# A fused transformer kernel on Trainium2: expert rows gathered through records, two loop tiles loaded ahead of the barrier, 16 expert tiles in the batch lists in place of 24

## The chip, the cores and the metric

The kernel runs on one core of one Trainium2 chip. The metric is device time in microseconds (us) of one execution. The engines are TensorE (PE, with its weight loads as PEld), VectorE (DVE), ScalarE (ACT) and GpSimd (POOL); SyncE (SP) issues most of the DMAs.

## The reference, cut to what matters

The input is x, 4 batches of 1024 tokens of 256 numbers. Two layers follow; each attention and each feed-forward is wrapped in a modulated layer norm and a gate.

```python
# layer 0
h = layernorm(x) * (1 + ca) + sa
x = x + ga * attention0(h)             # one head, softmax over the queries, causal
h = layernorm(x) * (1 + cb) + sb
x = x + gb * fp4_ffn(h)                # 704 wide, operands rounded to FP4 in blocks of 16
# layer 1
h = layernorm(x) * (1 + ca) + sa
x = x + ga * shaped_attention(h)       # 16 heads: beta * att + alpha * I - gamma * mean so far
h = layernorm(x) * (1 + cb) + sb       # (modulation of its own)
u = h + attention(layernorm(h))        # 16 heads, causal, Wq, Wk, Wv, Wp with biases
m = layernorm(u)                       # gains ln2_g, ln2_b: the rows that go to the experts
logits = m @ gate_W + gate_b           # 8 experts
top_v, top_i = top_k(logits, 2);  w = softmax(top_v)
y = sum over the 2 experts e of w_e * (gelu(m @ W1[e] + b1[e]) @ W2[e] + b2[e])    # 1024 wide
x = x + gb * (u + y)
```

Each of the 4096 tokens goes to 2 of the 8 experts, so 8192 expert rows are computed. They are packed by expert into tiles of 128 slots; with the part-filled ones there are at most 71 tiles.

## The kernel before

**Stages.** The batches pass one behind the other through layer 0, the first attention of layer 1, the second attention, and the routing; the work of neighbouring batches overlaps. The two attentions run in 32 groups, eight for each batch (four of each kind): `maxima` (scores once, for the row maximum on DVE), `score` (scores again, transposed, and ACT's exponentials `er`), `product` (times the values `vg`). Beside the attention stand *lanes* of other work: the FP4 layer (`round_d` on POOL and DVE rounds an operand), the layer norms (`root_l`, `root_c` on POOL), the values of a group (`values` on POOL, writing `vg`), and at a batch's end projection, `ln5` (the rows m), `gate`, `top2`, `count` (L2371, L2372: how many tokens chose each expert so far, as matmuls of `v`), `route` (the slot of each token) and `send`.

**Sends.** `send(b, t)` on POOL scatters, for each of eight row tiles t and both choices, 128 rows of 1 KB into the buffer `xs_d` (L1342) and 128 records of 20 B into `mt_d` (L1343), both by the slot numbers `slot_i`. A record holds the weight of the choice and the number of the token. `slot_i` and the buffers of rows are reused, so the next `top2` or `lng` waits for the sends of an older batch. After the last batch's counts, `pad` scatters zeros behind the last used slot of each expert (L1350).

**Expert tiles.** One tile takes its row tile `xg` and its record `mt_in` from the two buffers by plain loads on SP (`x_get`), its expert's weights `w1c` (1 MB, `w1_in`, also SP), turns `xg` on TensorE (L2376) and copies it on ACT, multiplies by `w1c` in 32 matmuls (`up`, L2382), applies gelu on ACT, multiplies by the resident `W2s` in 16 accumulating pairs (`down`, L2389), scales on DVE (`gain`, then `yout`, L1995), and adds the 128 rows to `acc_d` by the token numbers in the record: `put` on POOL, an indirect DMA that accumulates (L1354). Each put waits until the put before it has landed. There are two copies of `xg`, `w1c`, `yo`, and eight of `mt_in`.

The first `EARLY` = 24 tiles are full tiles made of records of batches 0 to 2 alone; they stand in the lists beside batch 3's second attention. When the lists of all engines are done there is a barrier (`batches_end`), and the `LATE` = 47 other tiles run in a loop: their tables are read from registers, with `x_next` and `w1_next` on SP, `turn_x` and so on in step, and `put_late` on POOL. The loop's first loads are issued behind the barrier.

**What sets the order.** A planner (`Flow`) builds each engine's list ahead of time. Every step is a *job* with an engine, an estimated cost, a lag and the jobs it follows. Lanes are sequences of jobs; at each point the planner takes, among the heads of all lanes, by start time and by urgency: the length of the chain behind a job, with each lane's costs multiplied by an entry of `WEIGHTS`. `REACH` and `TURN` are further numbers in that choice; `TURN["pe"]` and `TURN["act"]` are how much urgency it takes to change the kind of operands on TensorE (bf16 or f32) or the table on ACT. On the chip each engine executes its list strictly in order, with waits on semaphores. The order of these lists thus decides what a wait holds up.

## Time and profile before

| | |
|---|---|
| median of 3 runs | 2962.23 us (2960.75 to 2965.35) |
| the profiled execution | 2963.17 us, of which the span of the profile is 2961.0 |
| granted TensorE clock, mean over the span | 0.928 of full speed |
| PE busy | 2524.9 us, 85% |
| DVE busy | 1738.5 us, 59% |
| ACT busy | 1284.0 us, 43% |
| POOL busy | 798.1 us, 27% |
| DMA | 249 MB moved, a mean of 84 GB/s |

A busy share is an average over the whole span. The view of busy time by stretch gives it for one stage, with the count of instructions in brackets; the granted clock there is a share of full speed. In the view of single instructions in order of time, the bracket behind a row is the time for which that engine had been idle just before, and what ended the wait: an engine and its tile, a DMA, an engine's own queue (PEq, DVEq, POOLq), or "issue", where nothing that the profile shows was waited for.

### The profile page before, as it was taken

What the parts mean: (1) busy time and instruction counts of PE and PEld (TensorE: products, weight loads), DVE (VectorE), ACT (ScalarE), POOL (GpSimd) and SP (SyncE); (2) the same over time, 40 slices, a digit from 0 to 9 for tenths busy, and PEclk for the clock granted to TensorE, in tenths of its full rate; (3) what the DMA queues carried; (4) which work ended last, traced back from release to release, by engine and by line L of the source; (5) the groups of instructions that cost most, each with busy time, mean ns of one, the idle gap of its engine ahead of it and who ended that gap; (6) DMA issues with size and microseconds to landing.
All of it is one profiled execution on the core that took longest, in us unless ns stands there. A gap on an engine that the chain in (4) does not pass through costs nothing.

```text
span 2961.0 us, 47754 instructions
## 1 busy us (share of the span) xinstructions
PE 2524.9 (85%) x15323; PEld 1533.2 (52%) x15324; DVE 1738.5 (59%) x3352; ACT 1284.0 (43%) x2961; POOL 798.1 (27%) x906
## 2 busy tenths in 40 slices
PE   5757899788999978899999589999578899699997
PEld 2435444354444435444454354444233578589996
DVE  5457456687665688666565776777446436233332
ACT  1212445445645544365544335554345573133332
POOL 2023311243311127331020741232420014512221
PEclk8879899899999989999999799999879999899998
DMA  8000501014311103232020032232053445466665
GB/s 214 0 0 2 158 22 23 1 62 140 87 23 40 36 12 100 58 108 74 23 64 2 28 110 43 81 91 48 26 192 73 142 131 151 108 192 180 183 184 152
DMA packets 189698, 249.04 MB, mean 84 GB/s; under 512 B 51242, under 2 KB 149354, under 8 KB 189290
## 3 DMA queue, kind: packets, MB, share of 16 engines
q1 hardware_dynamic: 173758, 227.44, 26.0%
q0 software_dynamic: 15728, 18.92, 3.7%
q8 instruction: 115, 1.88, 0.3%
q14 instruction: 97, 0.79, 0.1%
HBM read 167.04 MB, written 82.67 MB: 84 GB/s over the span
## 4 chain that ended last, share of the span: by engine, by line
PE 53%; issue 16%; DVE 12%; POOLq 7%; POOL 5%; DMA 3%; DVEq 2%; ACT 2%; SPq 1%; ACTq 0%
PE ps L2382 8%; PE ps L2389 7%; PE ps L2360 7%; DVE mcol L2026 6%; PE ps L2342 5%; PE ps L2312 5%; PE ps L2179 4%; PE ps L2208 4%; PE ps L2188 2%; POOL xs_d L1342 2%; PE ps L2224 2%; POOL mt_d L1343 2%; PE ps L2236 2%; PE ps L2256 1%; PE ps L2315 1%
## 5 line engine op out<-in xcount | busy, mean ns | idle before, releaser
L1523 ACT ACTIVATE er<-ps 128x512 f32<-128x512 f32 (+3 forms) x1536 | 659.9, 494 | 575.4 <-PE ps L2346 276.6
L2026 DVE TENSOR_REDUCE mcol<-ps 128x1 f32<-128x768 f32 (+6 forms) x704 | 692.9, 1026 | 239.8 <-PE ps L2315 230.3
L2342 PE MATMUL ps<-qs,ks 99*128 99x512 bf16 (+3 forms) x1536 | 430.5, 338 | 41.7 <-ACT er L1523 21.8
L2312 PE MATMUL ps<-ks,qs 96*128 96x512 bf16 (+3 forms) x1536 | 395.8, 340 | 81.5 <-DVE mcol L2026 62.6
L2360 PE MATMUL ps<-er,vg 128*32 128x512 f32 (+3 forms) x3072 | 330.8, 509 | 17.2 <-POOLq L1287 14.4
L2382 PE MATMUL ps<-xgT,w1c 128*128 128x128 f32 x2272 | 272.2, 279 | 19.9 <-DVE yo L1995 16.0
L2382 PEld LDWEIGHTS ps<-xgT,w1c 128*128 128x128 f32 x2272 | 265.3, 195 | 22.6 <-issue 20.8
L2342 PEld LDWEIGHTS ps<-qs,ks 99*128 99x128 bf16 x1536 | 146.4, 99 | 244.4 <-ACT er L1523 137.5
L2389 PE MATMUL ps<-W2s,midT 128*128 x1136 | 259.9, 382 | 9.8 <-ACT midT L1551 4.2
L2312 PEld LDWEIGHTS ps<-ks,qs 96*128 96x128 bf16 x1536 | 124.7, 100 | 275.4 <-DVE mcol L2026 175.1
L1354 POOL DMA_INDIRECT acc_d<-yo,mt_in x71 | 109.8, 1547 | 469.4 <-DVE yo L1998 446.2
L2389 PEld LDWEIGHTS ps<-W2s,midT 128*128 128x128 f32 x1136 | 211.6, 191 | 40.3 <-issue 13.9
L2315 PE MATMUL ps<-mask_q,identb 128*128 128x128 bf16 x1024 | 217.7, 227 | 0.0
L2346 PE MATMUL ps<-mask_k,identb 128*128 128x128 bf16 x1024 | 208.6, 223 | 0.0
L1995 DVE TENSOR_TENSOR yo<-ps,b2s 128x256 f32<-128x256 f32 x71 | 30.2, 425 | 252.4 <-PE ps L2389 214.1
L2236 PE MATMUL ps<-w_gate_up,hT 128*128 128x512 f32 (+1 forms) x512 | 168.3, 482 | 5.5 <-ACT hT L1433 2.2
L1579 ACT ACTIVATE midT<-ps,b1c 128x128 f32<-128x128 f32 x376 | 107.5, 369 | 104.2 <-PE ps L2382 104.2
L2315 PEld LDWEIGHTS ps<-mask_q,identb 128*128 128x128 bf16 x1024 | 102.9, 101 | 77.4 <-issue 17.3
L2236 PEld LDWEIGHTS ps<-w_gate_up,hT 128*128 128x128 f32 x512 | 94.0, 198 | 80.8 <-issue 72.5
L2360 PEld LDWEIGHTS ps<-er,vg 128*32 128x32 f32 x3072 | 63.7, 109 | 124.7 <-issue 74.8
L2208 PE MATMUL ps<-qT,kT 128*128 128x512 f32 x256 | 120.7, 616 | 0.1
L1990 DVE SCALAR_TENSOR_TENSOR share<-gb,mt_in,share 128x256 f32<-128x256 f32 x213 | 103.2, 485 | 16.3 <-issue 0.4
(314 smaller groups left out, 3552.0 us busy)
## 6 DMA issues: line engine op xcount, KB each, us to landing
w1c<-in_W SPq DMA_DIRECT2D x71, 1024.0 KB
parts_d<-split_p SPq DMA_DIRECT2D x64, 384.0 KB, 2.6
qs<-parts_d SPq DMA_DIRECT2D x64, 384.0 KB, 5.6
ks<-parts_d SPq DMA_DIRECT2D x64, 384.0 KB, 6.9
parts_d<-split_p SPq DMA_DIRECT2D x64, 256.0 KB, 2.8
xg<-xs_d SPq DMA_DIRECT2D x71, 128.0 KB
parts_d<-split_p SPq DMA_DIRECT2D x64, 128.0 KB, 2.8
W2s<-in_W SPq DMA_DIRECT2D x8, 1024.0 KB, 10.9
```

What stands on the lines that cost most here:

```text
L1523: act.activation(er[:, piece % ER, off:], ps[:, bank, off:], ACT.Exp, scale=SCALE1).then_inc(s_read["act"], 1)
L2026: dve.reduce_max(units, part, AX.X, negate=True).then_inc(s_read["dve"], 1)
L2179: mm = pe.matmul(ps[:, bank], w[:, c, c0:c0 + P], src[:, c, half * BANK:(half + 1) * BANK], start=(c == 0), stop=(c == KC - 1))
L2208: mm = pe.matmul(ps[:, bank + half], kT[:, c, j * P:(j + 1) * P], qT[:, c, half * BANK:(half + 1) * BANK], start=(c == 0), stop=(c == KC - 1))
L2236: mm = pe.matmul(bank2(bank)[:, lo:hi], hT[:, c, t * P:(t + 1) * P], wgu[:, m, c, lo:hi], start=(c == 0), stop=(c == KC - 1))
L2312: mm = pe.matmul(part, qs[slot][0:STACK, half, hh, qt % 4 * P:(qt % 4 + 1) * P], ks[slot][0:STACK, lo // BANK, hh, 0:n], start=True, stop= ...
L2315: mm = pe.matmul(part[:, n - P:n], identb[:], mask_q[:], start=False, stop=True)
L2342: mm = pe.matmul(ps[:, bank, off:], ks[slot][0:STACK + NPART, kt // 4, hh, kt % 4 * P:(kt % 4 + 1) * P], qs[slot][0:STACK + NPART, qc, hh, ...
L2346: mm = pe.matmul(ps[:, bank, off:off + P], identb[:], mask_k[:], start=False, stop=True)
L2360: pe.matmul(ps[32 * hh:32 * hh + 32, YB, off:], vg[:, gg % 2, kt, hh], er[:, (n * HG + hh) % ER, off:], start=(kt == 0), stop=(kt == final ...
L2382: mm = pe.matmul(dst, w1c[:, k, c, rows_of], xgT[:, k, c * P:(c + 1) * P], start=(c == 0), stop=(c == KC - 1))
L2389: mm = pe.matmul(ps[:, bank, 0:D], midT[:, k, c], w[:, c], start=(c == 0), stop=(c == HC - 1))
```

## The change

1. **Rows are stored once and gathered.** The buffer `xs_d` goes. When a batch's `ln5` rows are done, SP stores them with one 1 MB DMA to `rows_d` in the order of the tokens (`rows_out`). POOL's `send` scatters the records alone: 16 indirect DMAs a batch in place of 32, and the 8 pads go. A tile loads its record on SP (`rec_in`, eight slots, up to six tiles ahead), and then POOL gathers its 128 rows from `rows_d` by the token numbers in the record (`fetch`, an indirect DMA into `xg`). Unused slots hold the numbers of spare rows. Where `lng` waited for an older batch's last send, it now waits for that batch's `rows_out`.
2. **`EARLY` goes from 24 to 16**, so `LATE` from 47 to 55.
3. **The first two loop tiles are loaded ahead of the barrier.** Record, rows and `w1c` of tiles 16 and 17 are jobs in the lists (`rec_in`, `fetch`, `w1_in` with j of 16 and 17). In the loop, `fetch_late(i + 4)` stands in front of `put_late(i)` on POOL.
4. **The planner's numbers** `WEIGHTS`, `REACH` and `TURN["pe"]` are others.

The diff, cut to its core (waits that count 32 in place of 64, and smaller zero fills, are left out):

```diff
-EARLY = 24
+EARLY = 16
...
-        jobs.append(job("dve", "lng", n, i, cost=2.0, after=[("root_l", n, 2)] + [("send", n - 2, TT - 1)] * (n > 1)))
+        jobs.append(job("dve", "lng", n, i, cost=2.0, after=[("root_l", n, 2)] + [("rows_out", n - 2)] * (n > 1)))
...
+    jobs.append(job("sp", "rows_out", b, cost=0.8, lag=7.0, after=[("ln5", b, 3)]))
...
-        jobs.append(job("pool", "send", b, t, cost=5.2, lag=2.5, after=[("route", b)]))
+        jobs.append(job("pool", "send", b, t, cost=2.6, lag=2.5, after=[("route", b)]))
...
-        for e in range(NE):
-            jobs.append(job("pool", "pad", e, cost=1.1, lag=2.5, after=[("late_tiles",)]))
...
     def get(j):
-        after = [("consts_in",), ("early_tiles",)] + [("xturn", j - 2)] * (j > 1) + [("put", j - 8)] * (j > 7)
-        jobs.append(job("sp", "x_get", j, cost=0.2, lag=2.4, after=after))
+        after = [("consts_in",), ("early_tiles",), ("send", B - 2, TT - 1)] + [("put", j - 8)] * (j > 7)
+        after += [("late_tiles",), ("send", B - 1, TT - 1)] * (j >= EARLY)
+        jobs.append(job("sp", "rec_in", j, cost=0.2, lag=2.4, after=after))
+
+    def fetch(j):
+        jobs.append(job("pool", "fetch", j, cost=1.3, lag=3.0, after=[("rec_in", j), ("rows_out", B - 2 + (j >= EARLY))] + [("xturn", j - 2)] * (j > 1)))
...
-REACH = 0.08
+REACH = 0.2
-WEIGHTS = (0.8, 0.602, 1.576, 0.933, 1.25, 1.075, 0.446, 0.754)
-TURN = {"pe": 10.0, "act": 10.0}
+WEIGHTS = (1.2, 1.3, 1.496, 1.4, 1.75, 1.317, 0.211, 0.039)
+TURN = {"pe": 30.0, "act": 10.0}
...
-            def tile_in(row, k, slot):
-                sp.dma_start(xg[:, k], xs_d[bass.ds(row, P)]).then_inc(s_xg[k], 16)
-                sp.dma_start(mt_in[:, slot], mt_d[bass.ds(row, P)]).then_inc(s_xg[k], 16)
+            def tile_in(row, slot):
+                sp.dma_start(mt_in[:, slot], mt_d[bass.ds(row, P)]).then_inc(s_rec[slot], 16)
...
+            def rows_out(b):
+                sp.wait_ge(s_flat, 4 * b + 4)
+                if b == B - 1:
+                    sp.wait_ge(s_fill, 16 * FILLS)
+                sp.dma_start(rows_d[b * T:(b + 1) * T].rearrange("(t p) d -> p t d", p=P), h[b % 2][:]).then_inc(s_rows, 16)
...
             run("sp", sp_jobs)
             sp.wait_ge(s_bout, 16 * B)
-            sp.wait_ge(s_sent[B - 1], 64 * TT)
-            sp.wait_ge(s_pad, 16 * NE)
+            sp.wait_ge(s_sent[B - 1], 32 * TT)
+            sp.wait_ge(s_rows, 16 * B)
+            sp.wait_ge(s_tab, 2)
             batches_end(sp)
...
             def sp_step(i, half, n):
-                if not isinstance(i, int) or i + 1 < LATE:
-                    x_next(i + 1, n + 1)
-                w1_next(i, n)
-
-            x_next(0, 0)
+                if not isinstance(i, int) or i + 2 < LATE:
+                    x_next(i + 2, n + 2)
+                if not isinstance(i, int) or i >= 2:
+                    w1_next(i, n)
...
                 for n in range(2):
                     to = bass.IndirectOffsetOnAxis(ap=slot_i[:, n, t:t + 1], axis=0)
-                    pool.indirect_dma_start(xs_d, to, h[b % 2][:, t], None).then_inc(s_sent[b], 16)
                     pool.indirect_dma_start(mt_d, to, mt[:, t, n], None).then_inc(s_sent[b], 16)
...
+            def fetch_x(k, slot):
+                pool.indirect_dma_start(xg[:, k], None, rows_d,
+                                        bass.IndirectOffsetOnAxis(ap=mt_in[:, slot, MW - 1:MW].bitcast(I32), axis=0)).then_inc(s_xg[k], 16)
...
+            def fetch_late(i):
+                if i >= 2:
+                    pool.wait_ge(s_tx, i - 1)
+                pool.wait_ge(s_rec[i % 8], 16 * ((EARLY + i) // 8 + 1))
+                fetch_x(i % 2, i % 8)
+
+            pool.wait_ge(s_rows, 16 * B)
+            for i in range(2, 4):
+                fetch_late(i)
             for i in range(LATE):
+                if i + 4 < LATE:
+                    fetch_late(i + 4)
                 put_late(i, i)
```

**How the lists move.** On POOL around the sends of batch 1, before: `L1342` and `L1343` are the two scatters of a send, `round_t` and `h_50` the rounding of the next batch's FP4 operand, `rstd` the root of its layer norm, `x<-x,tx` the addition of an attention group's result.

```order
L1343 DMA mt_d<-mt,slot_i 33920x5
L1342 DMA xs_d<-h_,slot_i 33920x256
L1343 DMA mt_d<-mt,slot_i 33920x5
L1310 TENSOR_TENSOR x<-x,tx 128x4x64
L1243 TENSOR_TENSOR round_t<-round_t,round_c 128x1024
L1245 TENSOR_TENSOR h_50<-round_t,sc 128x1024
L1342 DMA xs_d<-h_,slot_i 33920x256
L1343 DMA mt_d<-mt,slot_i 33920x5
L1342 DMA xs_d<-h_,slot_i 33920x256
L1343 DMA mt_d<-mt,slot_i 33920x5
L1207 TENSOR_TENSOR rstd<-mv,eps 128x8
L1209 TENSOR_TENSOR rstd<-rstd,mhalf 128x8
```

The same place on POOL now (`L1365` is the scatter of a record, `E` the mask of a group's values, `vg` the values):

```order
L1333 TENSOR_TENSOR x<-x,tx 128x4x64
L1258 TENSOR_TENSOR E<-E,downto 128x128 x2
L1365 DMA mt_d<-mt,slot_i 33920x5 x16
L1333 TENSOR_TENSOR x<-x,tx 128x4x64
L1307 TENSOR_TENSOR vg<-h,mod_g 128x4x16 x8
L1258 TENSOR_TENSOR E<-E,downto 128x128
L1333 TENSOR_TENSOR x<-x,tx 128x4x64
L1230 TENSOR_TENSOR rstd<-mv,eps 128x8
L1232 TENSOR_TENSOR rstd<-rstd,mhalf 128x8
L1266 TENSOR_TENSOR round_t<-round_t,round_c 128x1024
L1268 TENSOR_TENSOR h_50<-round_t,sc 128x1024
```

Before, the roundings and the root stood between the sends; now all 16 scatters stand in one row, ahead of the last additions of the group and of the root and the roundings.

On POOL at the end of the lists, before, from the last of batch 3's sends: `L1350` is a pad, `L1354` a put.

```order
L1342 DMA xs_d<-h_,slot_i 33920x256
L1343 DMA mt_d<-mt,slot_i 33920x5
L1348 MEMSET zrow 128x256
L1350 DMA xs_d<-zrow,v 33920x256
L1354 DMA acc_d<-yo,mt_in 8192x256
L1350 DMA xs_d<-zrow,v 33920x256 x3
L1354 DMA acc_d<-yo,mt_in 8192x256
L1350 DMA xs_d<-zrow,v 33920x256 x3
L1354 DMA acc_d<-yo,mt_in 8192x256
L1350 DMA xs_d<-zrow,v 33920x256
L1354 DMA acc_d<-yo,mt_in 8192x256 x53
```

And now, from the gather of tile 13 on (`L1368` is a gather, `L1382` a put):

```order
L1368 DMA xg<-rows_d,mt_in 128x256
L1365 DMA mt_d<-mt,slot_i 33920x5 x12
L1382 DMA acc_d<-yo,mt_in 4352x256
L1368 DMA xg<-rows_d,mt_in 128x256
L1365 DMA mt_d<-mt,slot_i 33920x5 x2
L1382 DMA acc_d<-yo,mt_in 4352x256
L1368 DMA xg<-rows_d,mt_in 128x256
L1365 DMA mt_d<-mt,slot_i 33920x5 x2
L1382 DMA acc_d<-yo,mt_in 4352x256 x3
L1368 DMA xg<-rows_d,mt_in 128x256
L1382 DMA acc_d<-yo,mt_in 4352x256
```

Sixteen scatters stand there in place of 32 and eight pads, and the gathers of tiles 14 and on have joined the puts in POOL's list. On TensorE, of the 24 early tiles 8 up and 9 down products stood behind the count of batch 3 (16 up, 15 down ahead of it); of the 16 there are now 6 up and 7 down behind it (10 up, 9 down ahead). The loop's first turn and products follow them in both.

## Rows read from the trace of the kernel before

**Rows 1.** Busy time of each engine, its share of the span, and instructions.

```profile
PE 2524.9 (85%) x15323; PEld 1533.2 (52%) x15324; DVE 1738.5 (59%) x3352; ACT 1284.0 (43%) x2961; POOL 798.1 (27%) x906
```

**Rows 2.** By stretch: us; busy PE, PEld, DVE, ACT, POOL; clock, DMA, GB/s.

```profile
1110.00:1200.00 90.00, 77.75 (x288) 47.81 (x286) 74.08 (x112) 31.60 (x57) 67.31 (x58) 0.93 0.34 111
1630.00:1680.00 50.00, 19.72 (x99) 10.91 (x98) 38.76 (x81) 9.36 (x20) 38.12 (x32) 0.62 0.10 32
2063.00:2131.00 68.00, 49.73 (x364) 19.49 (x361) 33.45 (x77) 33.12 (x79) 35.29 (x43) 0.90 0.10 33
2333.00:2491.40 158.40, 153.43 (x1057) 130.34 (x1056) 64.38 (x188) 94.08 (x218) 33.85 (x24) 0.98 0.47 136
2491.40:2597.60 106.20, 68.55 (x423) 61.28 (x421) 38.45 (x124) 22.27 (x74) 54.93 (x51) 0.86 0.46 129
2597.60:2936.20 338.60, 338.56 (x2331) 317.43 (x2332) 123.37 (x315) 124.20 (x421) 69.29 (x45) 0.99 0.65 178
```

**Rows 3.** Instructions in order of time: start us, us, engine, line [idle before <-releaser].

```profile
2491.38 0.33 PE L2371 MATMUL ps<-v,upto 128*128 128x64 f32 x2
...
2497.31 1.04 POOL L1342 DMA_INDIRECT xs_d<-h_,slot_i  x1 [2.87 <-DVEq L1895]
...
2518.76 0.38 PE L2376 MATMUL ps<-ident,xg 128*128 128x128 f32 x2
...
2526.63 0.38 PE L2376 MATMUL ps<-ident,xg 128*128 128x128 f32 x2
...
2537.03 0.96 POOL L1343 DMA_INDIRECT mt_d<-mt,slot_i  x1 [0.30 <-issue]
...
2549.44 3.75 PE L2382 MATMUL ps<-xgT,w1c 128*128 128x128 f32 x16 [13.39 <-DVE yo L1995]
...
2574.44 7.17 PE L2389 MATMUL ps<-W2s,midT 128*128 x32 [0.37 <-issue]
...
2589.28 0.17 DVE L1984 COPY b1c<-b_col 128x8 f32 x1 [6.33 <-POOLq L938]
...
2597.64 5.44 PE L2382 MATMUL ps<-xgT,w1c 128*128 128x128 f32 x32 [3.81 <-DMA w1c<-in_W]
```

**Rows 4.** POOL's groups: busy us, mean ns of one, idle time before, its releasers.

```profile
L1354 POOL DMA_INDIRECT acc_d<-yo,mt_in x71 | 109.8, 1547 | 469.4 <-DVE yo L1998 446.2 <-DMA acc_d<-yo,mt_in 22.1 <-issue 1.2
L1343 POOL DMA_INDIRECT mt_d<-mt,slot_i x64 | 62.3, 974 | 19.5 <-issue 19.5
```

**Rows 5.** The puts' line (L1354): time from issue to landing.

```profile
DMA to landing us min/median/max: 3.5/3.8/7.0
```

**Rows 6.** In order of time, DVE and POOL, ends of batches 1 and 2.

```profile
1638.71 1.22 DVE L1615 SCALAR_TENSOR_TENSOR round_t<-round_t,round_c 128x1024 f32<-128x1024 f32 x1
...
1650.32 0.65 DVE L1680 BATCH_NORM_AGGREGATE mv<-st 128x2 f32<-128x6 f32 x8
...
1647.95 3.02 POOL L1243 TENSOR_TENSOR round_t<-round_t,round_c 128x1024 f32<-128x1024 f32 x1 [1.17 <-issue]
...
1654.39 1.90 POOL L1342 DMA_INDIRECT xs_d<-h_,slot_i  x1 [0.82 <-issue]
...
1661.54 1.67 POOL L1209 TENSOR_TENSOR rstd<-rstd,mhalf 128x8 f32<-128x8 f32 x1 [1.21 <-issue]
...
2104.23 2.25 POOL L1284 TENSOR_TENSOR vg<-h_,mod_g 128x64 f32<-128x64 f32 x8 [2.24 <-issue]
```

**Rows 7.** In order of time, TensorE, from bf16 to f32 products and back.

```profile
1406.33 0.22 PE L2346 MATMUL ps<-mask_k,identb 128*128 128x128 bf16 x1
1406.39 0.49 PE L2312 MATMUL ps<-ks,qs 96*128 96x512 bf16 x2
...
1406.99 0.22 PE L2346 MATMUL ps<-mask_k,identb 128*128 128x128 bf16 x1
1407.14 1.06 PE L2360 MATMUL ps<-er,vg 128*32 128x512 f32 x8
```

**Rows 8.** ACT's table loads as a group, columns as in group 4.

```profile
L1523 ACT ACT_TABLE_LOAD x21 | 26.9, 1283 | 20.4 <-PE ps L2346 17.2 <-PE ps L2342 2.9
```

More of the change, by code:

```diff
@@ L318, in gain @@
     def gain(j):
-        jobs.append(job("dve", "gain", j, cost=2.1, after=[("x_get", j), ("consts_in",)] + [("yout", j - 2)] * (j > 1)))
+        jobs.append(job("dve", "gain", j, cost=2.1, after=[("fetch", j), ("consts_in",)] + [("yout", j - 2)] * (j > 1)))
+    for j in range(6):
+        get(j)
     for j in range(2):
-        get(j)
+        fetch(j)
         turn(j)
         weights(j)
+        columns(j)
+    fetch(2)
+    fetch(3)
     up(0)
@@ L899, in build @@
         s_sent = [sem(f"rows{b}_sent") for b in range(B)]
[L900 removed]
+        s_rows = sem("rows_stored")
+        s_rec = [sem(f"record{n}_in") for n in range(8)]
         s_xg = [sem("x0_in"), sem("x1_in")]
```

92 lines of the change are left out of this document (49 added, 43 removed).

## The prediction, made before the changed kernel ran

> **What bounds the kernel now.** I read the engines' totals first, then busy time by stretch, then single instructions in order of time where a stretch has idle TensorE, last the groups of POOL. TensorE is busy 85% of the span [rows 1] and is the bound wherever it has no gaps, so the question is where its gaps are and which of them the change closes. The loop over the late tiles has none: 338.56 of 338.6 us for 47 tiles [rows 2], 7.20 us each. The stretch in which batch 3's attention and the first early tiles run together is nearly full as well, 153.43 of 158.4 us. The gaps lie behind it and in three older stretches. From batch 3's count matmul at 2491.38 to the loop's first expert matmul at 2597.64, TensorE works 68.55 of 106.2 us [rows 2, 3]. Around the sends of batches 0, 1 and 2 it works 77.75 of 90, 19.72 of 50 and 49.73 of 68 us, and POOL is busy for 67, 38 and 35 us of these [rows 2].
>
> What POOL does there is issue scatters. Batch 3's 32 sends go from 2497.31 to 2537.99, one every 1.28 us (39.7 us from the first's start to the last's, 31 steps); pads and puts follow, and TensorE stands 13.39 us until the scaling of an earlier tile frees its bank; that scaling waited for a put that stood behind the sends [rows 3]. Of the 1.28 us POOL is busy 0.97 [rows 4].
>
> **The change, part by part.** The sum is made on the profiled execution, a span of 2961.0 us, and is a shift of it.
>
> *Tail behind the count.* Before, 8 up and 9 down products stand on TensorE behind the count; after, 6 and 7, as the order shows. A tile takes 7.20 us in the loop and 7.87 among the early ones (turn to turn, 2518.76 to 2526.63 [rows 3]); 6.5 tiles at 7.7 are 50 us. POOL now has 16 sends (20 us) in place of 32 sends and 8 pads (51 us), and 12 of the 16, 15 us, stand ahead of put 9 and of the gather of tile 14. Route ends 5.9 us behind the count (first send at 2497.31), so put 9 issues at about 21 and gather 14 at about 23 us behind the count; turn 14 would be due at 23 and gets its rows at about 26: a stall of 3 us. From the last down product's end at 2581.61 (the row at 2574.44 plus 7.17) to the loop's first up product 16.0 us pass now: the scaling and the last put, the barrier (DVE's first copy behind it starts at 2589.28), then the row load, the turn, and 3.81 us of waiting for the weights [rows 3]. Both loads are now ahead of the barrier. What stays is 7.7 us up to about 2589.3 and some 1.1 us for a turn and its copy (a turn takes 0.38 [rows 3]): 8.8 us. Together 50 + 3 + 9 = 62 against 106: minus 44.
>
> *Eight tiles go into the loop*: 8 at 7.20 us, plus 58. I take the loop's period as unchanged: POOL gets a gather per tile, by its nearest rows between 0.97 us (a plain scatter) and 1.55 us (the accumulating put) [rows 4], and has 69.29 busy of 338.6 us there [rows 2]. The gather of a tile is issued behind the put five tiles earlier, two steps ahead of its turn, and lands in about 4 us like a put (median 3.8 [rows 5]), so 7 us of slack cover it; without them each tile would wait up to that long.
>
> *Tiles that leave the stretch before the count*: 15 down products stand ahead of the count before, 9 after, so 6 tiles less, 6 at 7.4 = 44 us of TensorE. If TensorE were the only bound there, the count comes 44 us earlier; if the attention's own chain were, 0. With 97% busy it is near the first; I take minus 38, since the scores' waits for ACT then have less to hide behind. Tail in sum: -44 + 58 - 38 = **-24**, with ends -31 and +14.
>
> *Sends of batches 0 to 2.* Each loses 16 scatters, 20 us of POOL. Batch 1 is the clearest: its first rounding is ready on DVE at 1639.93 and POOL takes it at 1647.95; batch 2's moments are ready at 1650.97 and POOL's root takes them at 1661.54; each time sends stood ahead [rows 6]. In the new order all 16 sends lie ahead of these, beside attention that has other work. The first wait is 8 us, the second 10.6, and they lie partly in one another: I take -12, with ends 0 and -20 (the idle TensorE there is 30 us, of which DVE's own chain keeps a part). Batch 0: TensorE idle 12 us in 90; the order leaves the sends among the same work, so -6, ends 0 and -12. Batch 2: before, the values of its last group are made only at 2104.23, behind sends [rows 6], and TensorE idles; after, they stand ahead, but the sends stand close to the end of that group and hold its last addition by about 5 us. I take -4, ends +5 and -14.
>
> *What the planner's numbers move.* Counted over the whole orders, TensorE goes between bf16 and f32 jobs 684 times in place of 874, so 95 fewer steps from bf16 to f32. Such a step costs 0.09 us: the f32 product starts 0.15 us behind the bf16 mask, where a bf16 matmul starts 0.06 behind one [rows 7]. That is 9 us; TensorE is the bound in somewhat over half of the time, so -5, ends 0 and -9. ACT loads its tables 39 times in place of 47, at 1.283 us [rows 8]: 10 us of an engine that is 43% busy [rows 1]; I take 0, ends 0 and -10. By the Trainium skill, ScalarE: Activation LUTs, section Table sets: the hidden batching unit, a load is about 2.7 us; the saving would be 21 us by that, and the measured 1.283 decides. For the rest of the reordering no row gives a sign: 0, ends -15 and +15.
>
> *Parts at no cost:* the four stores of rows, 1 MB each on SP, while the DMA engines are a tenth to a third busy in the sends' stretches [rows 2]. Each waits for the last ln5, and behind it on SP stand maxima and stacks of a later group, some half a group of attention away. If that cover fails, each costs what SP waits, a few us.
>
> Sum: -24 - 12 - 6 - 4 - 5 = **-51 us**, a span of 2910 and an execution of 2912 (2963.17 stood 2.2 over its span). The median of the three runs was 0.9 under the profiled execution: **2911 us**.
>
> **The rivals.** *A, the filler was needed.* Without 6 tiles in it, the stretch before the count keeps its length, because the scores, exponentials and products of the last group set it. For it: ACT is 94.08 us busy of 158.4. Against it: TensorE is 97% busy [rows 2]. Tail +14 and the rest -27: 2949.
>
> *B, more is gained.* Tail and batch 1 at their good ends, and half of the way there in the others: about 2880. For it: idle TensorE also shows a lower granted clock, 0.62 in batch 1's stretch and 0.86 in the tail against 0.99 in the loop [rows 2], so closing a gap gains more than the gap.
>
> *C, slower: the gather binds the loop.* POOL's sequence per tile is gather, then put, and each put waits for the landing of the put before. If gathers and puts of this one queue in effect follow one another from issue to landing, a tile takes two landings and two gaps of 0.3: 8.2 us at the median of 3.8, and 9.6 if both land in 4.5, between the median and the longest of 7.0 [rows 5]. Over 55 tiles against 7.20 that is +55 and +132: 2966 and 3043. It decides from the point where POOL's cycle exceeds 7.20. A longer issue does the same: with 1.54 for the put and 0.6 of gaps, a gather over 5.1 us binds; the slowest scatter in these rows took 1.90 us, while DVE was busy [rows 6]. By the Trainium skill, SBUF — State Buffer, section SBUF: two separate sides, a DMA issued by GpSimd can take five times as long beside some VectorE copies, since its descriptors cannot be written meanwhile; with that on 1.54 us the gather would take 7.7, a tile 9.8 and the kernel about 3055. That rule speaks against moving the rows' load from SP to POOL; the trace has twofold at most, so it gets 0.02 of the chances below.
>
> *D, nothing:* POOL's sends were hidden and the reordering eats the rest, within 6 us of 2962.
>
> **How the numbers follow.** Forecast, 2885 to 2938, 0.62; A, 2938 to 2956, 0.17; B, under 2885, 0.09; C and other losses by the reordering, over 2968, 0.08; D 0.04. The range leaves out half of B, C, and the edge of A: 2878 to 2952. The errors of the terms, taken as independent (tail 20, batches 6, 9 and 9, steps 4, ACT 5, reorder 15), give 29, and 1.3 times that is the same width. A change of 0.2%, 6 us, is about what a measurement of this kernel can tell from none. Faster by more than that: forecast, A and B, 0.88; same 0.04; slower 0.08.
>
> **What would show it.** In the changed profile: the loop stays within 0.05 us of 7.20 a tile over 55 tiles, with TensorE full (if 8.2, C); the stretch from the count to the loop's first up product is 58 to 70 us; from the last down product to that up product 8 to 11; the count itself stands near 2426 (2491 - 38 - 27), where A would put it near 2464; around batch 1's sends TensorE idles under 20 us; POOL's busy time falls by 72 sends and pads (some 70 us) and rises by 71 gathers (69 to 110 us). The argument would be wrong if the count came early and the end did not, or if a stretch before 2060 that has no sends in it grew by over 15 us.

## The result: 2910.3 us, and the profile after

The changed kernel takes 2910.29 us (median of 4 runs, 2909.09 to 2910.93) against 2961.49 us for the kernel before beside it; the ratio is 0.9824, with a 95% interval of 0.9809 to 0.9840. Forecast were 2911 us. The profiled span went from 2961.0 to 2909.2 us: 51.8 us less, where the sum had said 51.

The totals of the engines after, as in [rows 1]:

```profile
PE 2519.1 (87%) x15323; PEld 1536.8 (53%) x15324; DVE 1740.9 (60%) x3350; ACT 1270.1 (44%) x2953; POOL 794.6 (27%) x904
```

TensorE has the same work and 46 us less idle time. POOL's busy time is nearly the same, as 71 gathers have come for 72 scatters and pads. Busy time by stretch, columns as in [rows 2]: the old place of batch 1's end, the stretch ahead of batch 3's count, the one from the count to the loop's first expert matmul, and 396 us of the loop:

```profile
1630.00:1680.00 50.00, 31.59 (x147) 17.93 (x146) 41.62 (x81) 18.20 (x35) 20.75 (x16) 0.83 0.00 1
2280.00:2422.20 142.20, 134.43 (x916) 104.71 (x915) 65.12 (x170) 81.05 (x188) 38.01 (x31) 0.93 0.45 134
2422.20:2488.00 65.80, 51.28 (x324) 46.28 (x322) 31.13 (x103) 17.21 (x56) 33.67 (x29) 0.92 0.51 127
2488.00:2884.00 396.00, 396.00 (x2728) 371.22 (x2729) 150.84 (x376) 145.78 (x494) 136.85 (x106) 1.00 0.64 176
```

The stretch behind the count was 106.2 us long with 37.7 us idle [rows 2]; it is 65.8 with 14.5. The loop has no gap: 55 tiles in 396.0 us, 7.20 us each, as before. The same stretch of the tail in order of time, which answers to [rows 3] (several engines; L2408 is the count, L1365 a record's scatter, L1382 a put, L2032 the scaling, L2413 a turn, L2419 up, L2426 down):

```profile
2422.18 0.33 PE L2408 MATMUL ps<-v,upto 128*128 128x64 f32 x2
...
2428.38 1.02 POOL L1365 DMA_INDIRECT mt_d<-mt,slot_i  x1 [1.78 <-DVEq L1934]
...
2440.44 0.42 DVE L2032 TENSOR_TENSOR yo<-ps,b2s 128x256 f32<-128x256 f32 x1 [0.86 <-issue]
...
2441.01 5.17 PE L2419 MATMUL ps<-xgT,w1c 128*128 128x128 f32 x32 [2.92 <-DVE yo L2032]
...
2443.92 1.60 POOL L1382 DMA_INDIRECT acc_d<-yo,mt_in  x1 [0.30 <-issue]
...
2469.77 7.17 PE L2426 MATMUL ps<-W2s,midT 128*128 x32 [0.37 <-issue]
...
2486.77 1.12 PE L2413 MATMUL ps<-ident,xg 128*128 128x128 f32 x4 [9.82 <-POOLq L954]
2487.97 5.58 PE L2419 MATMUL ps<-xgT,w1c 128*128 128x128 f32 x32
```

TensorE no longer stands 13.39 us in the middle of the sends; what stays is 2.92 us for a scaling and 9.82 us at the barrier. POOL's groups, as in [rows 4], and the landing of the gathers (the line of L1368), as in [rows 5]:

```profile
L1382 POOL DMA_INDIRECT acc_d<-yo,mt_in x71 | 112.8, 1588 | 329.2 <-DVE yo L2035 307.8 <-DMA acc_d<-yo,mt_in 15.7 <-PE ps L2419 4.2
L1368 POOL DMA_INDIRECT xg<-rows_d,mt_in x71 | 70.7, 996 | 77.4 <-DMA mt_in<-mt_d 46.6 <-issue 19.5 <-PE ps L2413 11.0
L1365 POOL DMA_INDIRECT mt_d<-mt,slot_i x64 | 63.3, 990 | 40.9 <-issue 20.7 <-DVEq L1934 20.1
...
DMA to landing us min/median/max: 2.7/4.4/6.1
```

A gather holds POOL for 1.00 us, close to the lower bound of 0.97 that the prediction had taken from a scatter, and lands in 4.4 us.

Where the 51.8 us went is read from marks that every version has: the end of the last product matmul of an attention group (96 of these matmuls belong to each group), the count of batch 3, the loop's first up product, and the end. All are us in the profiled executions:

| kernel | group 11 | 12 | 19 | 20 | 27 | 28 | 30 | count | first loop up | end |
|---|---|---|---|---|---|---|---|---|---|---|
| before | 1089.6 | 1275.6 | 1637.3 | 1803.7 | 2130.7 | 2250.5 | 2321.2 | 2491.4 | 2597.6 | 2961.0 |
| after | 1091.5 | 1268.7 | 1635.5 | 1802.8 | 2094.9 | 2222.5 | 2297.0 | 2422.2 | 2488.0 | 2909.2 |
| e1, old numbers | 1090.3 | 1265.8 | 1635.4 | 1800.5 | 2125.0 | 2244.0 | 2315.2 | 2451.2 | 2515.7 | 2937.5 |
| e2, new numbers alone | 1090.7 | 1276.0 | 1647.8 | 1818.1 | 2110.4 | 2248.4 | 2320.3 | 2468.5 | 2590.9 | 2955.1 |
| e5, sends twice | 1088.8 | 1281.5 | 1663.8 | 1831.4 | 2123.3 | 2268.9 | 2344.0 | 2462.5 | 2546.6 | 2968.7 |
| e9, sends moved | 1091.1 | 1261.2 | 1625.2 | 1793.2 | 2086.3 | 2205.0 | 2281.1 | 2398.4 | 2465.3 | 2887.2 |

Batch 0 ends between groups 11 and 12, batch 1 between 17 and 20, batch 2 between 26 and 28. The runs come from several chips: six of them have the same order up to group 27 (the changed kernel, e3, e4, e6, e8, e12), and their marks there lie between 2092.6 and 2096.9, so a difference of 4 us in a mark says little. Up to group 30 the change gains 24.2 us, from there to the count 45.0, behind the count 40.5; the loop gives back 58.1 (342.1 to 400.2 us, up to its last down product).

### The profile page after: what moved, and what is told of

Its sections match the earlier page's. It is cut to its first block, busy times and chain, and to the rows that moved or that the text cites. A ratio compares the mean times of both kernels' runs of the same rounds, so it can differ in the third digit from the quotient of the medians.

```text
span 2909.2 us, 47665 instructions
## 1 busy us (share of the span) xinstructions
PE 2519.1 (87%) x15323; PEld 1536.8 (53%) x15324; DVE 1740.9 (60%) x3350; ACT 1270.1 (44%) x2953; POOL 794.6 (27%) x904
## 4 chain that ended last, share of the span: by engine, by line
PE 51%; issue 16%; DVE 13%; POOLq 6%; DMA 5%; SPq 2%; POOL 2%; DVEq 2%; ACT 2%; ACTq 0%
PE ps L2419 7%; PE ps L2426 7%; PE ps L2349 7%; PE ps L2397 6%; DVE mcol L2063 6%; PE ps L2379 5%; PE ps L2216 4%; PE ps L2245 3%; PE ps L2273 2%; DMA ks<-parts_d 2%; PE ps L2225 2%; DMA acc_d<-yo,mt_in 1%; POOL mt_d L1365 1%; PE ps L2352 1%; PE ps L2261 1%
## 5 line engine op out<-in xcount | busy, mean ns | idle before, releaser
L2397 PE MATMUL ps<-er,vg 128*32 128x512 f32 (+3 forms) x3072 | 322.0, 510 | 1.1 <-POOLq L1310 0.6
L2419 PE MATMUL ps<-xgT,w1c 128*128 128x128 f32 x2272 | 275.1, 280 | 8.5 <-DVE yo L2032 6.0
L2419 PEld LDWEIGHTS ps<-xgT,w1c 128*128 128x128 f32 x2272 | 268.1, 197 | 10.4 <-issue 8.6
L2426 PE MATMUL ps<-W2s,midT 128*128 x1136 | 258.5, 381 | 1.2 <-issue 1.1
L2426 PEld LDWEIGHTS ps<-W2s,midT 128*128 128x128 f32 x1136 | 211.5, 191 | 28.4 <-issue 2.1
L1382 POOL DMA_INDIRECT acc_d<-yo,mt_in x71 | 112.8, 1588 | 329.2 <-DVE yo L2035 307.8
L1618 ACT ACTIVATE midT<-ps,b1c 128x128 f32<-128x128 f32 x440 | 125.9, 369 | 117.1 <-PE ps L2419 111.3
L2032 DVE TENSOR_TENSOR yo<-ps,b2s 128x256 f32<-128x256 f32 x71 | 30.2, 425 | 231.7 <-PE ps L2426 228.6
```

The costliest lines, as they stand in the source:

```text
L1618: mm = act.activation(midT[:, k, c], bank2(2 * k)[:, c * P:(c + 1) * P], ACT.Gelu, bias=b1c[:, k, c:c + 1])
L2397: pe.matmul(ps[32 * hh:32 * hh + 32, YB, off:], vg[:, gg % 2, kt, hh], er[:, (n * HG + hh) % ER, off:], start=(kt == 0), stop=(kt == final ...
L2419: mm = pe.matmul(dst, w1c[:, k, c, rows_of], xgT[:, k, c * P:(c + 1) * P], start=(c == 0), stop=(c == KC - 1))
L2426: mm = pe.matmul(ps[:, bank, 0:D], midT[:, k, c], w[:, c], start=(c == 0), stop=(c == HC - 1))
```

## The experiments

All runs stand against the kernel before on the same chip; it took 2966 to 2968 us on the chips of the experiments. The changed kernel's ratio, for comparison, is 0.9824, and 0.001 is 3 us.

| kernel | median us | ratio to before | 95% interval |
|---|---|---|---|
| e1, old numbers | 2939.95 | 0.9908 | 0.9894 to 0.9923 |
| e2, new numbers alone | 2959.01 | 0.9973 | 0.9962 to 0.9984 |
| e3, EARLY = 24 | 2915.06 | 0.9822 | 0.9808 to 0.9835 |
| e4, loads behind the barrier | 2912.87 | 0.9808 | 0.9795 to 0.9822 |
| e5, sends twice | 2970.81 | 1.0014 | 1.0004 to 1.0023 |
| e6, EARLY = 8 | 2934.50 | 0.9882 | 0.9867 to 0.9897 |
| e7, before with EARLY = 16 | 2968.19 | 0.9998 | 0.9987 to 1.0009 |
| e8, POOL's tail | 2909.48 | 0.9800 | 0.9786 to 0.9814 |
| e9, sends moved | 2897.64 | 0.9765 | 0.9747 to 0.9784 |
| e10, all mended | 2884.18 | 0.9719 | 0.9702 to 0.9736 |
| e11, old numbers, sends moved | 2936.64 | 0.9889 | 0.9870 to 0.9909 |
| e12, gather one step ahead | 2930.99 | 0.9874 | 0.9850 to 0.9898 |

**e1: the planner's numbers of before.**

```diff
-REACH = 0.2
-WEIGHTS = (1.2, 1.3, 1.496, 1.4, 1.75, 1.317, 0.211, 0.039)
-TURN = {"pe": 30.0, "act": 10.0}
+REACH = 0.08
+WEIGHTS = (0.8, 0.602, 1.576, 0.933, 1.25, 1.075, 0.446, 0.754)
+TURN = {"pe": 10.0, "act": 10.0}
```

> The changed kernel with the planner's WEIGHTS, REACH and TURN of the kernel before; scatters, gathers, early loads and the 16 early tiles as changed. Theory S (the gain ahead of the tiles, 25 us of the 69 by which the count of batch 3 comes earlier, is from POOL's halved scatters; the numbers are worth 5): 2915 us, 2905 to 2925. Rival N (the scatters were hidden, and the numbers made those 25): 2935 us or more, with the end of the product of group 27, which came 35.8 us earlier with the change, back near its old place.

Measured: 0.9908, which is 2935 us where the kernel before takes 2962, and 25 us over the changed kernel: rival N by the total. Group 27 ends at 2125.0, 5.7 us before its old time and not 35.8, and group 30 6.0 before it. With the old order, then, half the scatters are worth some 6 us ahead of the tiles. Another 10 us that e1 gives away lie behind group 30: from there to the end it takes 622.3 us, the changed kernel 612.2. The place on which the prediction had put 12 us is batch 1's end; POOL there in e1, in order of time (L1266 takes the rounding, L1232 the root, L1230 the step ahead of it), and a wait of TensorE (L2184 is a turn):

```profile
1643.64 2.34 POOL L1266 TENSOR_TENSOR round_t<-round_t,round_c 128x1024 f32<-128x1024 f32 x1 [1.39 <-issue]
...
1648.60 1.84 POOL L1232 TENSOR_TENSOR rstd<-rstd,mhalf 128x8 f32<-128x8 f32 x1
...
1664.53 0.20 POOL L1230 TENSOR_TENSOR rstd<-mv,eps 128x8 f32<-128x8 f32 x1 [5.43 <-DVEq L1720]
...
1670.52 1.97 PE L2184 MATMUL ps<-ident,v 128*128 128x128 f32 x8 [20.38 <-ACTq L1459]
```

and the stretch from group 19 to group 20, before and in e1:

```profile
1637.30:1803.70 166.40, 124.72 (x622) 71.00 (x623) 128.93 (x198) 63.93 (x121) 82.18 (x78) 0.87 0.22 68
```

```profile
1635.40:1800.50 165.10, 119.71 (x622) 68.47 (x623) 119.38 (x198) 63.67 (x121) 64.87 (x62) 0.89 0.20 58
```

The rounding is taken 4.3 us earlier than in [rows 6] and the root 12.9, as the prediction wanted. But POOL then waits 5.43 us for DVE's next statistics, while DVE works nearly without a gap from 1643.6 to 1664.4. ACT waits for the shift that follows this root and starts at 1668.37, and TensorE waits 20.38 us for ACT. TensorE is idle 45.4 us in the stretch, where it was 41.7. POOL had been late; DVE's list was the bound.

**e2: the new numbers alone, in the kernel before.** (The same three lines, the other way round.)

> The kernel before with the planner's new WEIGHTS, REACH and TURN and nothing else. Theory S: 2957 us, 2945 to 2967. Rival N: 2937 us or less. Behind batch 3's count there now stand 10 up and 11 down products in place of 8 and 9, in front of the same 32 sends and 8 pads.

Measured: 0.9973, 8 us under the kernel before, so S by the time. Within, it is neither: groups 19 to 27 take 462.6 us in place of 493.4, of which 25 us are idle time of TensorE (55.1 in place of 80.1) and the rest is work that now stands elsewhere; nearly all of it is given back around the sends. From group 11 to 19 it takes 9.4 us more, and from 27 to 28 18.2 more. Group 30 ends at 2320.3, 0.9 before its old time.

**e5: each record scattered twice, in the changed kernel's order** (and the waits count both).

```diff
                     pool.indirect_dma_start(mt_d, to, mt[:, t, n], None).then_inc(s_sent[b], 16)
+                    pool.indirect_dma_start(mt_e, to, mt[:, t, n], None).then_inc(s_sent[b], 16)
```

> The changed kernel, every list in the same order, but each record is scattered twice (the second time into a buffer that nobody reads), so POOL again issues 32 scatters a batch. Theory P (in this order POOL's scatters are on the path; the kernel before with the new numbers reached the product of group 30 23 us later than the changed kernel): that product comes 15 to 25 us later, and behind the count put 9 issues 18 us later and TensorE stands for it: 12 to 20 more; ratio to the changed kernel 1.009 to 1.015, a time about 40 us over it. Rival H (it is the planner's freedom, the cost of 2.6 in place of 5.2 that it was told, and not POOL's time): the product of group 30 within 8 us, and about 20 us over the changed kernel in all, from the tail alone.

Measured: 1.0014, 56 us over the changed kernel by the ratios, 59.5 by the spans: P, and more than it had said. Group 30 comes 47 us later and the tail behind the count takes 18.3 more. Busy time by stretch from group 11 to 12, 15 to 19 and 27 to 28, the changed kernel first and then e5:

```profile
1091.50:1268.70 177.20, 146.23 (x704) 85.53 (x705) 135.20 (x280) 66.86 (x133) 78.09 (x77) 0.90 0.19 55
1420.10:1635.50 215.40, 198.95 (x1272) 102.90 (x1268) 135.56 (x297) 103.11 (x236) 52.36 (x72) 0.96 0.15 35
...
2094.90:2222.50 127.60, 79.77 (x425) 39.71 (x425) 61.09 (x114) 46.67 (x94) 31.10 (x43) 0.73 0.45 141
```

```profile
1088.80:1281.50 192.70, 143.54 (x704) 83.21 (x704) 138.51 (x281) 66.56 (x133) 93.43 (x93) 0.88 0.17 50
1432.40:1663.80 231.40, 199.48 (x1271) 103.03 (x1268) 135.49 (x297) 103.09 (x236) 67.63 (x88) 0.93 0.14 33
...
2123.30:2268.90 145.60, 78.24 (x425) 38.83 (x425) 61.27 (x114) 46.53 (x94) 45.54 (x58) 0.72 0.40 124
```

The work is the same instruction for instruction but for 16 scatters a batch, and the idle time of TensorE grows from 31.0 to 49.2, from 16.4 to 31.9 and from 47.8 to 67.4 us: by 18.2, 15.5 and 19.6 us for 20 us of POOL each. In this order nearly every further microsecond of scatters at a batch's end is a microsecond of the kernel, at a POOL that is busy 27% of the span.

**e3 and e7: the number of early tiles, in the changed kernel and in the kernel before.** (`EARLY = 24` for 16, and `EARLY = 16` for 24.)

> The changed kernel with EARLY = 24 (47 loop tiles). All lists are the same up to the second half of batch 3's attention, and behind the count stand 6 up and 7 down products as with 16; so 8 tiles go from the loop (7.25 us each, 58 us) to the stretch ahead of the count, where TensorE has nearly no gaps. Theory T (a tile costs its TensorE time wherever it stands): minus 58 plus 8 tiles at 7.4 to 7.9 is plus 1 to plus 5: 2913 us, 2906 to 2920. Rival F (more filler closes gaps): 2900 or less. Rival B (24 was too many and 16 is itself a gain): 2925 or more.

> The kernel before with EARLY = 16 and nothing else. Lists are the same up to the second half of batch 3's attention. Behind the count stand 6 up and 7 down products, as in the changed kernel, but put 9 stands behind all 32 sends and three pads, 51 us behind the count and not 22. Theory T with POOL: the count comes 38 to 44 us earlier, the loop takes 58 us more, and the stretch from the count to the loop's first up product stays near 106, since TensorE waits for the scaling of tile 11, which waits for put 9: 2976 us, 2965 to 2986. Rival (the shorter stretch behind the count is due to the fewer tiles in it): that stretch falls to 85 or less, and 2955 or less.

Measured: 0.9822 against 0.9824, and 0.9998. T holds for e3: eight tiles cost the same in the loop and ahead of the count (count 61 us later, loop 57.2 us shorter, 65.6 us behind the count as against 65.8). e7 was to be 3 to 24 us slower than the kernel before, and is as fast: the count came 49.3 us earlier and not 38 to 44, and the stretch behind it is 97.1 us long, between theory and rival, with two tiles less in it. Between 16 and 24, the number of early tiles is by itself worth nothing in either kernel.

**e6: EARLY = 8.**

> The changed kernel with EARLY = 8 (63 loop tiles). No tile stands behind batch 3's count, so nothing covers route, 16 scatters, record, gather and barrier. Theory T: the 8 tiles cost 58 us more in the loop and 58 to 62 less ahead of it, and the stretch from the count to the loop's first up product, 65.8 us now with 14.5 of it idle, holds 30 to 40 us of idle time: 15 to 28 us over the changed kernel. Rival A (the tiles ahead of the count were needed as filler too: scores and exponentials of the last groups set that stretch): 35 us or more over it.

Measured: 0.9882, 17 us over the changed kernel (27 by the spans): T. Group 31 ends at 2362.2, with 16 early tiles at 2363.8. This says little on whether scores and exponentials need the tiles as filler, as only two tiles less stand ahead of the count here, 8 in place of 10, and one less ahead of group 31's end. Behind the count TensorE has 2.23 us of work in 46.3 us, 44 us idle where T had said 30 to 40:

```profile
2410.10:2456.40 46.30, 2.23 (x8) 1.64 (x8) 11.78 (x54) 0.38 (x2) 21.37 (x20) 0.50 0.20 58
```

**e4: the loads of the first two loop tiles behind the barrier again** (`rec_in`, `fetch` and `w1_in` of tiles 16 and 17 out of the lists, into the loop's start).

> The changed kernel with record, rows and weights of tiles 16 and 17 loaded behind the barrier. Lists are the same up to the second half of batch 3's attention; one tile more stands ahead of the count. From the last early down product to the loop's first up product 11.0 us pass in the changed kernel and 16.0 in the kernel before. Theory: record, gather and turn now follow one another behind the barrier, 16 to 21 us, so 5 to 10 us over the changed kernel. Rival (the barrier's own wait is all of it): within 3 us of it.

Measured: 0.9808, not distinguishable from 0.9824. The stretch from the last early down product to the loop's first up is 17.8 us, 6.7 longer, as the theory had it. But in e4's list one tile more stands ahead of the count, the count comes at the same time (2423.1), and count to first up is 65.9 us. The early loads save what they should at the barrier, but with them the list has one tile less ahead of the count, and net no gain of theirs shows: by the ratios e4 is 5 us under the changed kernel, with intervals that overlap.

**e8: the end of POOL's list.**

```diff
-            if eng is nc.sync:
+            if eng is nc.sync or eng is nc.gpsimd:
                 eng.sem_inc(s_batch, 1)
...
+POOL_LIST.remove(("put", (EARLY - 1,)))            # and put(EARLY - 1) right behind batches_end(pool)
+for late in (("fetch", (14,)), ("put", (9,))):
+    POOL_LIST.remove(late)
+    POOL_LIST.insert(POOL_LIST.index(("send", (B - 1, 1))) + 1, late)
```

> The changed kernel with three edits at the end of POOL's list: put 9 and the gather of tile 14 stand behind the second of batch 3's eight sends and not the sixth; put 15 stands behind the barrier; POOL signals the barrier without draining first (its drain took 5.41 us behind put 15). Theory: TensorE's 2.9 us of waiting for the scaling behind put 9 go, and the barrier opens when the last scaling is done, so from the last early down product to the loop's first up product 5 to 8 us pass in place of 11.0; 6 to 9 us under the changed kernel. Rival (the gather of tile 17, or the puts, are late anyway): within 2 us of it.

Measured: 0.9800, 7 us under by the ratios with intervals that overlap, so not settled by the time; by the trace one edit worked and one failed. From the last early down product to the loop's first up 3.5 us pass in place of 11.0. The moved put cost as much, so count to first up is 66.8 us as against 65.8 (in order of time, TensorE and POOL):

```profile
2436.51 5.44 PE L2425 MATMUL ps<-xgT,w1c 128*128 128x128 f32 x32 [2.92 <-DVE yo L2038]
...
2437.16 1.60 POOL L1387 DMA_INDIRECT acc_d<-yo,mt_in  x1 [8.46 <-DVE yo L2041]
...
2460.06 0.69 PE L2419 MATMUL ps<-ident,xg 128*128 128x128 f32 x2 [5.97 <-DMA xg<-rows_d,mt_in]
```

TensorE still waits 2.92 us for the scaling of tile 9, put or no put: DVE makes the table of the late tiles first, 2431 to 2440 in the changed kernel. POOL now waits 8.46 us for that scaling with twelve scatters and the gather of tile 15 queued behind, and TensorE then 5.97 us for that gather.

**e9: the scatters of batches 0 to 2 moved.** Here `moved` takes a job out of an engine's finished list and puts it behind another.

```diff
+for t in reversed(range(TT)):
+    moved("pool", ("send", (0, t)), ("values", (13,)))
+    moved("pool", ("send", (1, t)), ("values", (21,)) if t < 4 else ("hidden_d", (3, 4)))
+    moved("pool", ("send", (2, t)), ("values", (29,)))
```

> The changed kernel with the scatters of batches 0 to 2 moved down POOL's list to places where POOL waits 20 to 61 us in the changed kernel's trace (behind the values of group 13; behind those of group 21 and the next but four of the hidden roundings; behind those of group 29); all else in the same order. Theory P (in this order every scatter at a batch's end is on the path): the second 16 of a batch cost 18, 16 and 20 us of idle TensorE; the first 16 cost less, since some slack covers them: 8 to 15 for batch 0, 0 to 5 for batch 1 (POOL waited 5.5 us behind them), 7 for batch 2 (the last addition of group 27 starts 7.1 us behind its operand): 15 to 27 us under the changed kernel. Rival (the first 16 are covered): within 5 us of it.

Measured: 0.9765, 17 us under the changed kernel (22 by the spans; e9's profiled execution was the fastest of its five): P. What the first 16 scatters held up in the changed kernel is seen at batch 2's end (DVE and POOL in order of time; L1333 adds the group's result, L1713 takes the statistics of the sum):

```profile
2096.71 0.62 DVE L2093 TENSOR_TENSOR tx<-ps,rinv 128x64 f32<-128x64 f32 x4
...
2104.47 0.73 POOL L1333 TENSOR_TENSOR x<-x,tx 128x256 f32<-128x256 f32 x1
...
2106.28 1.40 DVE L1713 BATCH_NORM_STATS2 st<-x 128x6 f32<-128x256 f32 x4 [8.95 <-POOLq L1334]
```

The result is ready at 2097.3; POOL, busy with scatters, adds it at 2104.47, and DVE stands 8.95 us. By the marks, e9 gains 7.1 us from group 11 to 12 (batch 0) and 8.9 from 27 to 28 (batch 2); at batch 1, from group 12 to 20, its 2.1 us are within what the marks leave open. A further 7.9 us come between group 30 and the count, where no scatter was moved: the same work there ran at a lower granted clock in the changed kernel, which is told last.

**e10: as e9, and the tail mended after what e8 had shown.**

```diff
+moved("dve", ("late_tiles", ()), ("yout", (9,)))
+moved("pool", ("fetch", (14,)), ("send", (3, 1)))
+moved("pool", ("put", (9,)), ("send", (3, 1)))
+moved("pool", ("fetch", (15,)), ("send", (3, 5)))
+moved("pool", ("put", (10,)), ("send", (3, 5)))
+ORDER.order["pool"].remove(("put", (EARLY - 1,)))
```

> As e9, and at the end of the lists: the table of the late tiles (9 us on DVE) stands behind the scaling of tile 9 and not ahead of it, puts 9 and 10 and the gathers of tiles 14 and 15 stand behind the second and the sixth send, put 15 stands behind the barrier, and POOL signals the barrier without draining. Theory: TensorE's 2.9 us for the scaling of tile 9 go, and the 11.0 us from the last early down product to the loop's first up product become 3.5, as in e8, with no new wait for a gather: 9 to 11 us under e9, 25 to 38 under the changed kernel. Rival: the moved table holds tile 10's scaling or the scatters again, as the moved put did in e8: within 4 us of e9.

Measured: 0.9719, 31 us under the changed kernel and 14 under e9, the fastest of all. The time is the theory's, but the trace shows the rival's new wait too. By the spans e10 is only 3.5 under e9, whose profiled execution was 8.6 us under its median: the stretch behind the count went from 66.9 to 61.9 us, with 3.9 us at the barrier in place of 12.1, and one new wait of TensorE, 4.98 us for ACT's gelu, whose column copy stands behind the moved table on DVE.

**e11: the old numbers, with the scatters moved the same way.**

> The kernel of e1 (planner's numbers of before) with the scatters of batches 0 to 2 moved down POOL's list in the same way (behind the values of group 13, a late hidden rounding of batch 3, the values of group 29). Theory D (in the old order DVE's roundings and statistics set the batches' ends, and scatters are covered; halving them moved the product of group 30 by 6 us only): within 6 us of e1. Rival P (scatters are on the path in any order): 15 us or more under e1.

Measured: 0.9889 against e1's 0.9908: 6 us, with intervals that overlap; group 30 ends 3.2 us earlier, which is within what the marks leave open. D, at the edge of its range: in the old order the scatters are nearly all covered.

**e12: the loop's gathers one step ahead of their turn in place of two.**

```diff
-                if i + 4 < LATE:
-                    fetch_late(i + 4)
+                if i + 3 < LATE:
+                    fetch_late(i + 3)
```

> The changed kernel with the loop's gather issued one step ahead of its turn in place of two (three tiles ahead of the put, not four). In the changed kernel's loop a gather is issued 3.7 us ahead of the next turn (2707.09 against 2710.81) and lands 4.6 us after its issue (median). Theory L (what keeps the gather off the path is the lead, and its landing of 4.6 us would not fit in 3.7): each tile waits 0.6 to 0.9 us, 33 to 50 us over the changed kernel, TensorE with a gap before each turn. Rival (the landing counts as 3.8, like a put, as the prediction took it, and the queue gives nothing to wait for): within 8 us of it.

Measured: 0.9874, 15 us over the changed kernel; the loop takes 421.7 us in place of 400.2. The wait is the one that theory L named, and half of its size. In 416 us of e12's loop, the group of the turns (busy us and mean ns, then idle time and its releaser), one of them in order of time, and the landing of the gathers:

```profile
L2412 PE MATMUL ps<-ident,xg 128*128 128x128 f32 x106 | 21.7, 286 | 15.3 <-DMA xg<-rows_d,mt_in 15.2
```

```profile
2700.57 0.98 POOL L1368 DMA_INDIRECT xg<-rows_d,mt_in  x1 [0.30 <-issue]
...
2705.45 0.44 PE L2412 MATMUL ps<-ident,xg 128*128 128x128 f32 x2 [1.13 <-DMA xg<-rows_d,mt_in]
```

```profile
DMA to landing us min/median/max: 2.7/3.0/6.0
```

The median of 3.0 is not to be set against the 4.4 of the changed kernel: this trace records the landing of only 35 of the 71 gathers, those into one of the two copies of `xg`. Of the 17 waits of a turn for its rows, 15 are for the other copy, as the one shown: 4.9 us after the gather's issue. Of the 21.5 us that the loop takes longer, 15.2 are these waits. So the second step of lead is worth some 15 us in this loop, and the gather never was far from the path.

## Why the prediction was right, and where its working was not

**Tail.** Predicted -24 (-44 behind the count, +58 in the loop, -38 ahead of the count); measured -40.5, +58.1 and -45.0, in sum -27.4. The count was forecast near 2426 and came at 2422.2; count to first loop up 58 to 70, measured 65.8. The loop held its 7.20 us, so C is out: POOL waits some 4.4 us for the scaling in each tile, and e12 shows what would have had to be missing. A is out by the count itself, which came at 2422 where A had 2464; in e3 eight tiles more ahead of it cost 61 us, in e7 six less gave 49. Not all of the tail's gain is the tiles' and the scatters', though. From group 30 to the end the change gains 27.6 us, e1 with the old numbers 17.5, and e2 with the new numbers alone 5.0.

Three sizes inside were off. The barrier was put at 8.8 us and took 11.0: the sum had taken its 7.7 us from the old trace, in which the last put starts 2.5 us behind the last down product. Now it starts 4.6 behind it (2481.53 against 2476.94), because put 14 waited until put 13 had landed, 6.7 us after its issue; the put at that place before had landed after 3.7. Put 14 now, and the last put before:

```profile
2476.98 1.58 POOL L1382 DMA_INDIRECT acc_d<-yo,mt_in  x1 [4.59 <-DMA acc_d<-yo,mt_in]
```

```profile
2584.06 1.54 POOL L1354 DMA_INDIRECT acc_d<-yo,mt_in  x1 [2.99 <-DMA acc_d<-yo,mt_in]
```

The stall of 3 us behind the count was right in size (2.92) and wrong in cause: the prediction had the gather of tile 14 late behind the scatters, and it was the scaling of tile 9 behind the table on DVE. That gather was the next in line: it landed 2.9 us after its issue at 2445.83, and without the stall its turn, which ran at 2449.80, would have been due some 2 us before that landing (an estimate from these rows). And the -38 ahead of the count allowed 6 us for scores with less to hide behind, of which nothing was seen.

**Sends of batches 0 to 2: -22, and the planner's numbers: -5.** The sum of both is 27 and the trace shows 24.2 up to group 30, but not where the prediction had put it. TensorE's idle time between the marks, which is the length of a stretch less PE's busy time in it (us):

| kernel | 11 to 12 (batch 0) | 12 to 20 (batch 1) | 20 to 25 (no sends) | 25 to 30 (batch 2) | sum |
|---|---|---|---|---|---|
| before | 34.3 | 64.3 | 19.6 | 65.7 | 183.9 |
| after | 31.0 | 57.6 | 11.9 | 61.9 | 162.4 |
| e1, old numbers | 32.8 | 70.8 | 19.3 | 59.7 | 182.6 |
| e2, new numbers alone | 35.3 | 63.3 | 12.0 | 71.5 | 182.1 |
| e5, sends twice | 49.2 | 73.9 | 11.3 | 79.2 | 213.6 |
| e9, sends moved | 28.2 | 58.0 | 11.4 | 53.0 | 150.6 |
| before to after, forecast | -6 | -12 | 0 | -4 | -22 |
| before to after, measured | -3.3 | -6.7 | -7.7 | -3.8 | -21.5 |

The six kernels with the same order differ by 1 to 3 us in a column. TensorE's busy time from group 11 to 30 fell by 4.6 us besides, and group 11 came 1.9 later, which makes the 24.2. So batches 0 and 1 gave some 10 us of their 18. The 7.7 us between groups 20 and 25 lie where no sends stand and come from the new order alone (e2 has them, e1 has not): they are the rest of the reordering, which the prediction had put at 0. That this error made up for the other was luck. At the old place of batch 1's end the idle time did fall, from 30.3 to 18.4 us, as had been asked for; but the sends now stand at 1571 to 1591 us, and over groups 12 to 20 only 6.7 us of it are left. The stretch before, in the changed kernel and in e2 (columns as in [rows 2]; the new order has 65 matmuls elsewhere, so that the idle time is to be compared, not the length):

```profile
1803.70:2046.90 243.20, 223.57 (x1573) 110.76 (x1570) 175.49 (x302) 132.85 (x301) 60.17 (x77) 0.99 0.25 66
```

```profile
1802.80:2019.00 216.20, 204.29 (x1508) 100.78 (x1505) 162.83 (x282) 125.71 (x291) 52.13 (x71) 1.00 0.27 74
```

```profile
1818.10:2034.50 216.40, 204.41 (x1508) 100.81 (x1505) 163.04 (x282) 125.98 (x291) 52.03 (x71) 1.00 0.27 74
```

Nor can scatters and numbers be told apart in the change: the two do not add. Scatters halved in the old order give 6 us (before to e1), the new numbers alone 0.9 (before to e2), both together 24.2; 17 us belong to the pair. Read along one path, numbers first, halving the scatters is worth 23.3 us (e2 to after), which is the predicted 22; along the other it is 6.

The step that failed is the reasoning for batch 1: it took two waits from the old order, a rounding of 8 us and a root of 10.6 that stood behind scatters, as gain of the new one. In the old order these waits led nowhere, as DVE was late behind them (e1), and moving the scatters away altogether takes 2.3 us of idle time from that stretch (e11 has 68.5). In the new order other things stand behind the scatters: there a second 16 of batch 1 would be on the path (e5, 16.3 us), while its first 16 are covered (e9, 58.0 against 57.6). Batch 2 was read rightly, in both parts: the values now stand ahead of the sends (idle from group 25 to 27: 18.7 before, 6.5 after, and 6.5 in e2), and the sends would "hold its last addition by about 5 us", and hold it by 7.

**Kind switches** (-5) and **ACT's table loads** (0) were not tried alone, and no run shows the -5: e2 has the fewer steps, 343 in place of 437, and its TensorE is busy as long from group 11 to 30 as in the kernel before (1047.5 against 1047.7 us). The loads are 39 now, at 1283 ns as in [rows 8]. The Trainium skill (ScalarE: Activation LUTs, What ACT_TABLE_LOAD costs) makes up its 2.7 us from a load of 1283 ns and a drain. The load is as it says, and of a drain behind it the trace shows nothing: before, one load starts at 569.32 and its activation at 570.61. The Trainium skill's rule that spoke against the change (SBUF — State Buffer, SBUF: two separate sides) would, by the prediction's estimate, have made the issue of a gather 7.7 us; the 71 gathers held POOL for 0.94 to 1.21 us each, with DVE at work beside them, so this case doesn't show it.

So the tail came out close to its own terms, and the other half of the gain partly by luck; the range had just room for either of them to fail alone.

## What to carry to other kernels

A wait that a trace shows behind a busy engine is a gain only if nothing else arrives at the same place just after it; look for the next-latest input there (here DVE's statistics) before counting it. On an engine that works strictly by a list, few instructions in the wrong place cost their full time even at 27% busy: cheap work with a far deadline, like these scatters, goes where the engine's own trace shows it waiting. Here that was worth 17 us, of which some may be the clock's (below). When a change alters an order and a cost at once, test each alone and both: the terms may belong to the pair.
